# Attention loop of a hybrid block: position-bias table scaled once a phase, plain elementwise first layer, fewer remainder products, relus alternating between two engines

**Trace summary.** The page is one execution under the profiler, slowest core; times in us unless marked ns, Lnnn a source line. Parts: engine busy times, 40 slices in busy tenths (PEclk is TensorE's granted clock), DMA queues, the critical chain, the costliest instruction groups (busy, mean ns, idle before and its releaser), DMA issues. The chain is left out here.

```text
span 1214.4 us, 24294 instructions
## 1 busy us (share of the span) xinstructions
PE 1109.2 (91%) x9916; PEld 483.7 (40%) x9916; DVE 1021.6 (84%) x1323; ACT 936.9 (77%) x1125; POOL 133.8 (11%) x102
## 2 busy tenths in 40 slices
PE   6379999999999999999999999999899978988655
PEld 3222223232332323323323233232488867766443
DVE  7799999999999999999999999999445557988443
ACT  3679999999999999999999999999745523554312
POOL 0011010110101101101011010100000020021243
PEclk9579999999999999999999999999999988999668
DMA  3261010110110101101001011400000010002035
GB/s 111 57 220 36 1 36 11 27 36 1 36 36 2 36 1 36 36 2 36 16 21 36 1 36 36 154 1 1 1 1 1 1 70 1 2 20 95 23 111 172
DMA packets 26668, 47.29 MB, mean 39 GB/s; under 512 B 5316, under 2 KB 15249, under 8 KB 25663
## 3 DMA queue, kind: packets, MB, share of 16 engines
q1 hardware_dynamic: 23744, 41.45, 11.6%
q0 software_dynamic: 1728, 3.25, 0.8%
q10 hardware_dynamic: 1088, 1.05, 0.3%
HBM read 35.12 MB, written 12.10 MB: 39 GB/s over the span
## 5 line engine op out<-in xcount | busy, mean ns | idle before, releaser
L884 DVE SCALAR_TENSOR_TENSOR front_arena<-t_tm,cols_sb 128x1024 f32<-128x1024 f32 x512 | 641.5, 1298 | 2.8 <-PEq L812 2.3
L830 PE MATMUL ps<-front_arena,pbw_sb 64*64 64x512 f32 x4096 | 484.2, 602 | 9.0 <-DVE front_arena L893 5.2
L926 ACT ACTIVATE front_arena<-ps,cols_sb 128x1024 f32<-128x1024 f32 x384 | 420.9, 1120 | 39.1 <-PE ps L830 39.1
L830 PEld LDWEIGHTS ps<-front_arena,pbw_sb 64*64 64x64 f32 x4096 | 136.2, 132 | 350.6 <-ACT front_arena L926 222.1
L850 PE MATMUL ps<-front_arena,pbw_sb 128*32 128x512 f32 x2048 | 246.1, 598 | 0.0
L914 ACT ACTIVATE front_arena<-front_arena 128x1024 f32<-128x1024 f32 x224 | 237.9, 1062 | 4.2 <-DVE front_arena L884 4.2
L926 ACT ACTIVATE front_arena<-ps,pb_merged 128x1024 f32<-128x1024 f32 x128 | 144.9, 1132 | 0.0
L796 POOL TENSOR_SCALAR t_tm<-t_tm,negs 128x1024 f32<-128x1024 f32 x15 | 69.1, 4609 | 629.0 <-DMA t_tm<-log_offsets 629.0
L893 DVE TENSOR_SCALAR front_arena<-front_arena 128x1024 f32<-128x1024 f32 x160 | 109.2, 682 | 0.0
L850 PEld LDWEIGHTS ps<-front_arena,pbw_sb 128*32 128x32 f32 x2048 | 53.4, 109 | 128.6 <-issue 78.6
L837 PE MATMUL ps<-yp,alpha 64*64 64x512 bf16 x512 | 50.7, 376 | 0.0
(11 more groups left out here) (259 smaller groups left out, 1223.4 us busy)
## 6 DMA issues: line engine op xcount, KB each, us to landing
t_tm<-log_offsets SPq DMA_DIRECT2D x64, 256.0 KB, 4.6
expert_in<-front_arena SPq DMA_DIRECT2D x4, 514.0 KB
tail_arena<-expert_in SPq DMA_DIRECT2D x16, 128.5 KB, 2.3
x_cm<-in_x_cm SPq DMA_DIRECT2D x2, 1024.0 KB, 6.3
mlp_w_sb<-in_mlp_t SPq DMA_DIRECT2D x2, 1024.0 KB, 6.1
ew_a_sb<-in_ew_t SPq DMA_DIRECT2D x1, 2048.0 KB, 12.7
token_out<-front_arena SPq DMA_DIRECT2D x4, 512.0 KB
mlp_w_sb<-in_ew_t SPq DMA_DIRECT2D x1, 2048.0 KB, 7.3
```

Source lines behind the costliest of these rows:

```text
L830: last = pe.matmul(ps[i * HID:(i + 1) * HID, bank(s) + j, :], w2[r], h1[r, i * IB:(i + 1) * IB], start=True, stop=not merged(s))
L884: nc.vector.scalar_tensor_tensor(z1[:, s % Z_RING], tab[b][0][:, f, :].unsqueeze(1).to_broadcast([P, W, W]), cols[:, C_W1:C_W1 + 1], tab[b ...
L926: nc.scalar.activation(h2[:, s % H2_RING].rearrange("p j n -> p (j n)"), ps[:, bank(s):bank(s) + 2, :].rearrange("p a n -> p (a n)"), ACT. ...
```

**Timings so far.**

| what | value |
|---|---|
| median of 3 runs | 1215.69 us (1211.28 to 1216.01) |
| the profiled execution | 1216.2 us, span 1214.4 us |
| PE busy over the span (TensorE, matmul) | 1109.2 us, 91% |
| DVE busy (VectorE) | 1021.6 us, 84% |
| ACT busy (ScalarE) | 936.9 us, 77% |
| PE, DVE, ACT busy between 400 and 500 us, in the loop | 99.92, 96.74, 95.36 us |
| granted TensorE clock between 400 and 500 us | 1.00 |

**Computes.**

```python
pos = grid_q[:, :, None, :] - grid_kv[:, None, :, :]
bias = sign(pos) * log1p(abs(pos))
bias = relu(bias @ cpb_w1 + cpb_b1)
bias = relu(bias @ cpb_w2 + cpb_b2)
bias = (bias @ cpb_w3 + cpb_b3).reshape(b, GROUPS, H * W, Hd * Wd)
sim = einsum('bhid,bhjd->bhij', qh, kh) + bias
attn = softmax(sim, axis=-1)
out = einsum('bhij,bhjd->bhid', attn, vh)
```

**Modification.**

- VectorE multiplies the x table of a phase by the weight column once (`table_x`, 128x1024, for the next phase at step 18); `first` is then a plain tensor_tensor subtraction or maximum.
- Merged steps, with a maximum and a remainder product, come in every eighth step instead of every fourth; the others need a relu.
- The relus alternate: VectorE 7 of 16 steps (before 5), ScalarE 7 of 16 (as before, in other places).
- In the last stage the last two loads share a semaphore, which frees one for `tabx_ready`.

```diff
--- before.py
+++ after.py
@@ -721,7 +721,8 @@
         TOTAL = G * STEPS
         GROUP = 4
         AHEAD = 3
-        VECTOR_RELUS = (0, 2, 4, 8, 10)
+        VECTOR_RELUS = (0, 2, 4, 6, 9, 11, 13)
+        DVE_TABLE = 18
         with ExitStack() as mid:
             def msem(name):
                 return mid.enter_context(nc.semaphore(name))
@@ -729,7 +730,7 @@
             z1_free = msem("z1_free")
             z1_ready, h1_ready_v, h1_ready_a, h2_ready = (
                 msem(n) for n in "z1_ready h1_ready_v h1_ready_a h2_ready".split())
-            tab_ready = msem("tab_ready")
+            tab_ready, tabx_ready = msem("tab_ready"), msem("tabx_ready")
             block = mid.enter_context(nc.Block())
 
             AT_SCORES, AT_TURN, AT_MAX, AT_SHIFT, AT_AV = 1, 2, 3, 4, 6
@@ -737,7 +738,7 @@
             DVE_MAX, DVE_ROW, DVE_REST, DVE_LOW, DVE_OUT = 16, 20, 21, 24, 31
 
             def merged(s):
-                return s % MERGE == MERGE - 1
+                return s % (2 * MERGE) == 2 * MERGE - 1
 
             def on_vector(s):
                 return s % 16 in VECTOR_RELUS
@@ -881,10 +882,17 @@
 
                     b, f = s // JF % NB, point(s % JF)
                     dve.wait_ge(z1_free, s + 1)
-                    nc.vector.scalar_tensor_tensor(
+                    nc.vector.tensor_tensor(
                         z1[:, s % Z_RING], tab[b][0][:, f, :].unsqueeze(1).to_broadcast([P, W, W]),
-                        cols[:, C_W1:C_W1 + 1], tab[b][1][:, f, :].unsqueeze(2).to_broadcast([P, W, W]),
-                        ALU.mult, ALU.max if merged(s) else ALU.subtract).then_inc(z1_ready, 1)
+                        tab[b][1][:, f, :].unsqueeze(2).to_broadcast([P, W, W]),
+                        ALU.max if merged(s) else ALU.subtract).then_inc(z1_ready, 1)
+
+                def table_x(p):
+
+                    if p >= 1:
+                        dve.wait_ge(tab_ready, p)
+                    t = tab[p % NB][0].rearrange("p f w -> p (f w)")
+                    nc.vector.tensor_scalar(t, t, cols[:, C_W1:C_W1 + 1], None, ALU.mult).then_inc(tabx_ready, 1)
 
                 def relu1(s):
 
@@ -892,12 +900,15 @@
                     dve.wait_ge(z1_ready, s + 1)
                     nc.vector.tensor_scalar(z, z, 0.0, None, ALU.max).then_inc(h1_ready_v, 1)
 
+                table_x(0)
                 AT = {DVE_MAX: "max", DVE_ROW: "row", DVE_REST: "rest", DVE_LOW: "low", DVE_OUT: "out"}
                 for s in range(TOTAL):
                     p, k = divmod(s, JF)
-                    if k == 0 and p >= 1:
-                        dve.wait_ge(tab_ready, p)
+                    if k == 0:
+                        dve.wait_ge(tabx_ready, p + 1)
                     first(s)
+                    if k == DVE_TABLE and p + 1 < TOTAL // JF:
+                        table_x(p + 1)
                     if s >= 1 and on_vector(s - 1):
                         relu1(s - 1)
                     if k in AT and p >= 1:
@@ -1815,7 +1826,8 @@
             stored = esem("stored")
             loaded = [esem(f"loaded{i}") for i in range(IN_RING // 2)]
             sent = [esem(f"sent{i}") for i in range(OUT_RING)]
-            z_in = loaded + [esem(f"z_in{i}") for i in range(len(loaded), NT // 2)]
+            z_in = loaded + [esem(f"z_in{i}") for i in range(len(loaded), NT // 2 - 1)]
+            z_in.append(z_in[-1])
             block = moe.enter_context(nc.Block())
 
             def job_in(j):
@@ -1969,7 +1981,7 @@
                                                              ALU.mult, ALU.add)
                 link(ins)
                 for t in range(NT):
-                    dve.wait_ge(z_in[t // 2], 16 + (32 * (E // IN_RING) if t // 2 < len(loaded) else 0))
+                    dve.wait_ge(z_in[t // 2], 16 + (32 * (E // IN_RING) if t // 2 < len(loaded) else 16 if t // 2 >= NT // 2 - 2 else 0))
                     nc.vector.scalar_tensor_tensor(yg[:, t], yg[:, t], keep_c[:, t:t + 1], t_tm[:, t],
                                                    ALU.mult, ALU.add).then_inc(f_ready, 1)
```

**After the run.** Change in run time: -1.7%.

| | before | changed |
|---|---|---|
| median | 1215.85 us (1211.28 to 1216.99, 4 runs) | 1194.99 us (1191.39 to 1195.86, 4 runs) |
| span of the profiled execution | 1214.4 us | 1189.6 us |
| PE, DVE, ACT busy, 400 to 500 us | 99.92, 96.74, 95.36 us | 99.39, 99.70, 97.36 us |
| POOL busy over the span | 133.8 us | 316.3 us |
| one phase, from reciprocal to reciprocal, as 14 phases on average | 49.38 us | 48.16 us |

The ratio is 0.983, with a 95% interval of 0.981 to 0.985: 20.9 us faster.

A forecast was written before the change was run, and what follows sets the result against it. TensorE's chain with ScalarE bounded the kernel before, VectorE after: 47.8 + 3.0 - 2.1 = 48.7 us a phase, 0.6 us less over 16 phases, so 1215.7 - 9.6 = 1206 us, between 1194 and 1222 us.

The forecast's parts named there:

- TensorE's chain with ScalarE sets the pace before, VectorE only waits: Attention loop before the change: a phase lasts 49.30 us, VectorE idling only 1.50 us, at the reciprocal, waiting for TensorE.
- The plain operation takes 1.13 to 1.14 us instead of 1.20 us: VectorE's operation on 1024 columns, start to start; the cheaper form saves 32 x 0.065 = 2.1 us a phase.
- Four relus and a scaling cost 3.0 us: VectorE's added work per phase: four more relus and one table scaling, each 0.60 us from start to start.
- VectorE becomes the limit: Attention loop after the change: VectorE needs 48.7 us a phase, more than TensorE's about 47.7 us.
- VectorE has 47.8 us of work: VectorE's work per phase before the change, from the 49.30 us phase and its 1.50 us idle at the reciprocal.
- 16 phases times the saving: Whole attention loop: each phase loses 0.6 us, so 16 x 0.6 = 9.6 us off.
- TensorE loses 1.6 us a phase by four product groups, to 47.7 us: TensorE in the loop: four of eight remainder groups a phase go, at 0.40 us a group of four products.
- the even spread: ScalarE's seven relus in 16 steps, now evenly spread, should shorten its waits; no size given.
- The semaphore sharing in the tail costs well under 1 us: Tail of the kernel: the new semaphore sharing should cost well under 1 us.

**Why the direction was right and the size wrong.**

The kernel became 20.9 us faster (ratio 0.983, 0.981 to 0.985); 9.7 us were forecast. The 1195.0 us lie just inside the stated range, at its lower end. The main cause: in each of the loop's 16 phases TensorE, held up in part by ScalarE, set the pace before, with 49.3 us a phase; fewer remainder products (TensorE's extra small products in the steps without a relu) and relus placed evenly let it go at 47.9 us, as the changed kernel with four of VectorE's relus cut short shows; and the plain operation kept VectorE's work, in spite of four more relus, at 48.2 us, which is the new pace. Neither side gives this alone. With the plain operation and the scaled table alone the kernel took 1214.8 us, as before (ratio 1.000, 0.999 to 1.002). With the fewer products and the new relus alone it took 1224.6 us (ratio 1.007, 1.005 to 1.010), since VectorE then needed 50.1 us a phase.

- **"TensorE's chain with ScalarE sets the pace before, VectorE only waits": right.** Making VectorE's operation cheaper left a phase at 49.31 us, and its waits grew from 1.50 to 2.68 us. That ScalarE is part of the chain shows in the places of the relus, below.
- **"The plain operation takes 1.13 to 1.14 us instead of 1.20 us": right.** It takes 1.14 us from start to start; over 32 steps that saves 2 us a phase.
- **"Four relus and a scaling cost 3.0 us": right.** A relu took 0.60 us from start to start, the scaling 0.66 us.
- **"VectorE becomes the limit": right, narrowly.** It is busy for 99.7 of 100 us and waits nowhere between 404 and 512 us, and TensorE's weight loads now wait for VectorE's row maximum (11.3 us between 300 and 800 us). With four of its fourteen relus a phase cut to 32 columns, a phase fell only to 47.86 us, and VectorE waited 1.7 us in it: the two limits are 0.36 us apart.
- **"VectorE has 47.8 us of work", and so 48.7 us after the change: the term that was wrong.** It was the phase less the wait, and counted as work a stretch of 0.8 us in which GpSimd's table operation held VectorE up (four fused operations took 5.65 us instead of 4.87 us). With that operation cut to 32 columns in the kernel before, they took 4.86 us, and VectorE waited 2.23 us in all: its work was 47.1 us. A stretch costs its whole length where VectorE sets the pace: with the fused operation, the new relus and fewer products a phase took 50.08 us, and 49.30 us in the one phase in which GpSimd prepares no table. In the changed kernel the stretch is only 1.40 - 1.21 = 0.19 us, so 0.6 us of the term fell away. 48.7 - 0.6 = 48.1 us, and 48.22 us are measured. That is 0.5 us a phase below the forecast, some 7.7 us over 16 phases (16 x 1.08 us gained in a phase of the middle, less 9.6 us), out of 11.2 us by which the forecast missed. Why the stretch nearly vanished is open (last section).
- **"16 phases times the saving": left out the ends.** Of the 20.0 us between the start and the stage behind the loop, 16 phases at the 1.08 us of the middle ones give 17.3 us. The other 2.7 us come from phases that are not like the middle ones: the first full one took 50.27 us before and 48.22 us after, and the last full one, without GpSimd's table and the scaling, 49.31 and 47.36 us.
- **"TensorE loses 1.6 us a phase by four product groups, to 47.7 us": the end was right by luck, the path wrong.** Its pace turned out at 47.9 us, but 0.5 us of the 1.4 us came from where the relus stand. The prediction named the even spread and put it at nothing: with only the places of VectorE's five relus moved, so that ScalarE never has two steps with a relu in a row, the kernel before took 1204.7 us instead of 1213.0 us (ratio 0.992, 0.990 to 0.995), a phase 48.78 us. With the products back in every fourth step and the relus alternating, six on each engine, a phase took 48.55 us (1201.6 us in all). Between that and the changed kernel lie 0.33 us, because VectorE then sets the pace, and 0.7 us to the 47.86 us where it does not. From the run with only the places moved, which has as many relus on ScalarE, it is 0.9 us. By these two the four product groups are worth some 0.7 to 0.9 us, not the 1.6 us for which they keep TensorE busy. The run with the products back has one relu in 16 steps less on ScalarE, and the run with the places moved has the relus in other steps, so how this divides between products, places and ScalarE's work stays open.
- **"The semaphore sharing in the tail costs well under 1 us": nothing speaks against it.** The kernel with the plain operation and the scaled table alone has the sharing too and took as long as before (interval -1 to +2 us), and in the traces VectorE idles for 8.2 us before and 8.3 us after at that point of the last stage.

The Trainium skill says on its page "SBUF — State Buffer", section "Who interferes with whom", that a VectorE instruction with two inputs in SBUF contends with a GpSimd instruction that reads SBUF. The traces agree: 0.8 us on VectorE beside the full table, none beside the one of 32 columns. It also says, under "Summary: rules for kernel authors", that the one that comes second fully blocks until the first is done. The traces differ, and they decide here: VectorE went on at its usual pace through most of the 4.96 us that the GpSimd instruction is shown with, and lost 0.8 us, so the block covers only a part of the time shown (kernel before):

```profile
463.19 4.96 POOL L796 TENSOR_SCALAR t_tm<-t_tm,negs 128x1024 f32<-128x1024 f32 x1 [44.35 <-DMA t_tm<-log_offsets]
...
464.16 2.48 DVE L884 SCALAR_TENSOR_TENSOR front_arena<-t_tm,cols_sb 128x1024 f32<-128x1024 f32 x2
...
467.15 5.65 DVE L884 SCALAR_TENSOR_TENSOR front_arena<-t_tm,cols_sb 128x1024 f32<-128x1024 f32 x4
```

**What to carry to other kernels.**

Where three engines are each over 95% busy, work out each engine's sum per period, and ask of each change which of them it moves: a relief of one engine shows only as far as the next one's sum, and two changes that bring nothing or a loss alone can bring 1.7% together. Before counting work, look at where one engine has many steps of double work in a row; moving them costs nothing and gave 0.8% here (ratio 0.992). When an engine's work is taken as period less wait, look for single instructions that last longer than their like: that is a stall that another engine may give back.

**What the runs showed of the hardware that was not expected.**

GpSimd's table operation (128x1024, float32) lasted 4.6 us on average in the kernel before and 16.8 us in the changed one, with the same operands; the 32-column form still lasted 3.8 us on average (3.4 to 4.2 us), so only some 0.8 us of the 4.6 us go with the columns, as much as VectorE was held up. Spans of GpSimd are rough in these profiles. In the changed kernel one ran from 456.24 to 474.15 us (timeline, GpSimd, with VectorE's rows at its end):

```profile
456.24 17.91 POOL L797 TENSOR_SCALAR t_tm<-t_tm,negs 128x1024 f32<-128x1024 f32 x1 [30.32 <-DMA t_tm<-log_offsets]
```

```profile
473.00 0.68 DVE L684 TENSOR_REDUCE small<-ps 128x32 f32<-128x512 f32 x1
...
473.82 1.40 DVE L885 TENSOR_TENSOR front_arena<-t_tm 128x1024 f32<-128x1024 f32 x1
...
476.88 0.74 DVE L895 TENSOR_SCALAR t_tm<-t_tm,cols_sb 128x1024 f32<-128x1024 f32 x1
```

It ended 1.2 us after the start of a reduction that reads PSUM, the first instruction of VectorE in that stretch without a large SBUF input. In this kernel, as the rows read, it was GpSimd that waited for VectorE, not the other way round, and that is where the 0.6 us of the stretch went. With the fused operation and the same relus GpSimd took 4.1 to 5.8 us and VectorE was held up 0.8 us (three operations in 4.46 instead of 3.68 us). The kind of operation alone does not decide it: with the plain operation and the relus of before, GpSimd took 2.8 to 4.4 us in 14 of 15 phases (in one of them a relu took 1.53 instead of 0.68 us) and 17.7 us in the other. In that one VectorE shows no stretch, and GpSimd ended in an idle gap of VectorE, at 335.44 us, where VectorE waited for TensorE from 334.4 to 336.1 us:

```profile
317.75 17.69 POOL L797 TENSOR_SCALAR t_tm<-t_tm,negs 128x1024 f32<-128x1024 f32 x1 [47.22 <-DMA t_tm<-log_offsets]
```

```profile
336.14 0.69 DVE L684 TENSOR_REDUCE small<-ps 128x32 f32<-128x512 f32 x1 [1.76 <-PE ps L659]
```

With six relus on each engine and all the products it was the other way round, 16.7 to 18.4 us in 13 phases and 3.3 or 3.4 us in two. So one and the same kernel shows both outcomes: either VectorE loses 0.8 us and GpSimd is done in some 4 us, or VectorE loses next to nothing and GpSimd needs some 18 us. What decides between them was not settled. The margin is thin: VectorE scales the x table at 476.88 us behind a wait for this GpSimd operation, 2.7 us after its end.
